# A Mamba and mixture-of-experts kernel: where the last batch's feed-forward up and down products stand in TensorE's order

## The diff under test

The up products of the last batch, with their Relus and Squares, are no longer issued in the third batch's body. In the last body, one up stands after each pair of heads where two downs stood; the expert product moves from the head of the body to between the halves of the output product; all 16 downs are issued at five points of `meanwhile`, from after the gated squares to after the slot tables. ScalarE's order in the last body, the copy of the first down half and VectorE's sum of it move accordingly.

```diff
@@ -268,6 +268,13 @@
                 body(b, False)
             body(LASTB, True)
 
+        def batches_held(eng, body):
+
+            with eng.Fori(0, LASTB - 1) as b:
+                body(b, False, False)
+            body(LASTB - 1, False, True)
+            body(LASTB, True, False)
+
         def x_tile(b, half):
             return x[:, bass.ds(b * HALF + half, 1), :].rearrange("p a d -> p (a d)")
 
@@ -645,25 +652,36 @@
             square(0, 2)
             square(0, 3)
 
-            def body(b, last):
+            def gate_square(b, n):
+                act.wait_ge(s["g_ready"], 2 * b + n + 1)
+                at = slice(2 * n, 2 * n + 2)
+                act.activation(gsq[:, at, :], g[:, at, :], ACT.Square).then_inc(s["gsq_ready"], 1)
+
+            def body(b, last, hold):
                 i = b + 1
+                if last:
+                    for q in range(3):
+                        relu(b, q)
+                        square(b, q)
+                    gate_square(b, 0)
+                    relu(b, 3)
+                    gate_square(b, 1)
+                    square(b, 3)
                 if not last:
                     copy_T(i, False)
                     decays(i)
-                act.wait_ge(s["base_stored"], 16 * (b + 1))
-                copy_down(b, 0)
-                if not last:
+                    act.wait_ge(s["base_stored"], 16 * (b + 1))
+                    copy_down(b, 0)
                     decays_out(i)
                     copy_down(b, 1)
                     decay_row(i, False)
-                for n in range(2):
-                    act.wait_ge(s["g_ready"], 2 * b + n + 1)
-                    at = slice(2 * n, 2 * n + 2)
-                    act.activation(gsq[:, at, :], g[:, at, :], ACT.Square).then_inc(s["gsq_ready"], 1)
+                    gate_square(b, 0)
+                    gate_square(b, 1)
                 if not last:
                     silu_z(i, 0)
                     scale_conv(i)
                     silu_z(i, 1)
+                if not last and not hold:
                     relu(i, 0)
                     relu(i, 1)
                     square(i, 0)
@@ -678,15 +696,18 @@
                 if not last:
                     act.wait_ge(s["h1T_ps"], b + 1)
                     act.copy(h1T.rearrange("p k t -> p (k t)"), tB[:, :]).then_inc(s["h1T_ready"], 1)
+                if not last and not hold:
                     relu(i, 2)
                     relu(i, 3)
                     square(i, 2)
                     square(i, 3)
-            batches(act, body)
+            batches_held(act, body)
 
 
             act.wait_ge(s["ex_in"], 1)
             act.activation(small[:, 1], small[:, 0], ACT.Exp).then_inc(s["ex_out"], 1)
+            act.wait_ge(s["base_stored"], 16 * BATCH)
+            copy_down(LASTB, 0)
 
             def round_w1(t, par, first):
 
@@ -850,7 +871,7 @@
             pe.wait_ge(s["gate_ready"], 1)
 
             BETWEEN = (2, 4, 4, 3)
-            MEANWHILE = (2, 1, 0, 5)
+            MEANWHILE = (4, 1, 3, 4, 4)
 
             def ffn_down(half, f):
                 ins = pe.matmul(pW[half][:, 0:D], tok(u, f, half), wdn[:, f, :], start=(f == 0), stop=(f == KU - 1))
@@ -861,7 +882,7 @@
 
             def meanwhile(j):
 
-                at = KU + sum(MEANWHILE[:j])
+                at = sum(MEANWHILE[:j])
                 for half, f in downs[at:at + MEANWHILE[j]]:
                     ffn_down(half, f)
 
@@ -881,17 +902,21 @@
                                     start=True, stop=True)
                 ins.then_inc(s["ssq_ps"], 1)
 
-            def body(b, last):
-                i = b + 1
+            def project_expert(b):
 
                 pe.wait_ge(s["relu_ready"], PAIRS * (b + 1))
                 for half in range(HALF):
                     ins = product(pW[half][:, D:2 * D], [(tok(xnT, k, half), wexp[:, k, :]) for k in range(KD)])
                 ins.then_inc(s["wexp_ps"], 1)
 
-
+            def body(b, last, hold):
+                i = b + 1
+
+                if not last:
+                    project_expert(b)
                 pe.wait_ge(s["xdt_ready"], HALF * (b + 1))
-                pe.wait_ge(s["sq_ready"], PAIRS * (b + 1))
+                if not last:
+                    pe.wait_ge(s["sq_ready"], PAIRS * (b + 1))
                 n = 0
                 if not last:
                     n = KU * HALF - sum(BETWEEN)
@@ -911,19 +936,23 @@
                         lo = (hd % 2) * HD
                         pe.matmul(yb[lo:lo + HD, at + P:at + SEQ], xdt[:, 1, hd * HD:(hd + 1) * HD],
                                   L[:, hd % RING, SEQ:SB], start=False, stop=True).then_inc(s["y_ps"], 1)
-                    more = 2 if last else BETWEEN[pair]
-                    for half, f in downs[n:n + more]:
-                        ffn_down(half, f)
-                    n += more
+                    if last:
+                        ffn_up(b, pair)
+                    else:
+                        for half, f in downs[n:n + BETWEEN[pair]]:
+                            ffn_down(half, f)
+                        n += BETWEEN[pair]
                     if pair == 0 and not last:
                         project_dt(i)
 
                 if last:
                     pe.wait_ge(s["g_ready"], 2 * b + 1)
                     out_product(pO_last, range(KI // 2))
+                    project_expert(b)
                     pe.wait_ge(s["g_ready"], 2 * (b + 1))
                     out_product(pO_last, range(KI // 2, KI)).then_inc(s["o_ps"], 1)
                     gated_squares(b)
+                    pe.wait_ge(s["sq_ready"], PAIRS * (b + 1))
                     meanwhile(0)
                 else:
                     pe.wait_ge(s["hT_ready"], KD * (i + 1))
@@ -935,15 +964,16 @@
                     pe.wait_ge(s["g_ready"], 2 * (b + 1))
                     pe.wait_ge(s["gate_used"], i + 1)
                     out_product(pO, range(KI)).then_inc(s["o_ps"], 1)
-                if not last:
+                if not last and not hold:
                     ffn_up(i, 0)
                     ffn_up(i, 1)
                     ffn_up(i, 2)
 
                 pe.wait_ge(s["h1_ready"], HALF * (b + 1))
                 to_channels(tB, h1).then_inc(s["h1T_ps"], 1)
+                if not last and not hold:
+                    ffn_up(i, 3)
                 if not last:
-                    ffn_up(i, 3)
                     state_gram(i)
                     pe.wait_ge(s["dat_ready"], i + 1)
                 if last:
@@ -955,7 +985,7 @@
                 ins.then_inc(s["lg_ps"], 1)
                 if not last:
                     x_by_token(i, b + 1)
-            batches(pe, body)
+            batches_held(pe, body)
 
 
 
@@ -967,6 +997,7 @@
             pe.matmul(tA[:, 0:N], ones[:], incl.rearrange("p e t -> p (e t)"), start=False, stop=True)
             product(tA[:, N:N + NE], [(ones[:], incl[:, :, TILES - 1])]).then_inc(s["rank_ps"], 1)
 
+            meanwhile(3)
             pe.wait_ge(s["vtab_ready"], 2)
             pe.wait_ge(s["at_ready"], 1)
             for n in range(2 * TILES):
@@ -975,7 +1006,7 @@
                 ins = pe.matmul(tB[:, 0:2 * MTA], atlane[:, n, :], vtab[:, n, :], start=(n == 0),
                                 stop=(n == 2 * TILES - 1))
             ins.then_inc(s["tab_ps"], 1)
-            meanwhile(3)
+            meanwhile(4)
 
             def slot_weights():
                 pe.wait_ge(s["wtab_ready"], 3)
@@ -1255,8 +1286,6 @@
                     ffn_stats(chain, b)
                 ve.wait_ge(s["gsq_ready"], 2 * (b + 1))
                 ve.tensor_reduce(gsum[:], gsq.rearrange("p c t -> p t c"), AX.X, ALU.add).then_inc(s["gsum_ready"], 1)
-                if last:
-                    ffn_sum(b, 0)
                 if not last:
                     ffn_norm(b)
                     ve.wait_ge(s["scaled_ready"], CT * (i + 1))
@@ -1414,6 +1443,7 @@
             ve.wait_ge(s["xf_ready"], HALF * BATCH)
             ve.wait_ge(s["ssq2_ready"], HALF * BATCH)
             residual(x[:, LASTB * HALF:TILES, :])
+            ffn_sum(LASTB, 0)
             ve.wait_ge(s["tile_ready"], 1)
             rest_of_w1(0, 0)
             x_T(0, 0)
```

## What the kernel has to compute

```python
xn = layernorm(x)
# branch A, over all four batches
h   = mamba2(rmsnorm(xn) * w) + xn           # 8 heads, scan over 256 tokens, gate by silu(z), rmsnorm, out product
xf  = rmsnorm(h) * w_moe
logits = xf @ gate_w.T                       # top 2 of 8 experts, softmax of the two
A   = h + sum over the 2 experts of weight * (silu(xf @ w1[e].T) @ w2[e].T)
# branch B
u   = square(relu(xn @ up_w))                # 256 -> 1024: "up"
y   = u @ down_w + (xn @ expert_weight) * (sum of the 2 largest of xn @ gate_w)   # 1024 -> 256: "down"
B   = layernorm(y) * gamma + beta
out = x + A + B
```

## Where the time went without the edit

| what | value |
|---|---|
| time, median of 3 runs | 348.16 us |
| time of the profiled execution | 348.7 us |
| its span | 346.7 us |
| TensorE (PE) busy | 301.9 us, 87% |
| VectorE (DVE) busy | 255.6 us, 74% |
| ScalarE (ACT) busy | 181.3 us, 52% |
| GpSimd (POOL) busy | 133.4 us, 38% |
| mean granted TensorE clock | 0.962 |

### Profiler output for the unedited kernel

One profiled execution on the slowest core, in us unless ns is written; L12 is line 12 of the kernel. 1 busy time (PEld: TensorE's weight loads), 2 busy tenths in 40 slices (PEclk: granted clock), 3 DMA queues, 4 the chain that ended last, 5 costly groups with the idle time before them and its releaser, 6 DMA issues.

```text
span 346.7 us, 6318 instructions
## 1 busy us (share of the span) xinstructions
PE 301.9 (87%) x1684; PEld 255.4 (74%) x1685; DVE 255.6 (74%) x528; ACT 181.3 (52%) x303; POOL 133.4 (38%) x192
## 2 busy tenths in 40 slices
PE   1999899998999899966736899999999999999970
PEld 1888588776887678753534678898889888998860
DVE  3288958497666967488769888878888888878860
ACT  1755633834735535620302766657765777567720
POOL 4440244305431154301103725665455364545531
PEclk9999999999998999999955999999999999999996
DMA  7929997310301003010690412232131213121221
GB/s 242 364 99 375 412 388 252 122 60 0 121 0 61 1 0 122 0 61 2 225 290 15 153 31 60 34 45 45 30 45 30 45 30 45 30 45 30 40 36 15
DMA packets 21980, 34.70 MB, mean 100 GB/s; under 512 B 1584, under 2 KB 17520, under 8 KB 21968
## 3 DMA queue, kind: packets, MB, share of 16 engines
q1 hardware_dynamic: 17984, 28.92, 24.0%
q0 software_dynamic: 3984, 5.64, 9.5%
HBM read 29.54 MB, written 5.01 MB: 100 GB/s over the span
## 4 chain that ended last, share of the span: by engine, by line
PE 68%; DVE 17%; ACT 5%; issue 4%; DMA 3%; POOL 1%; DVEq 0%; ACTq 0%; POOLq 0%
PE bank L754 32%; PE bank L1027 10%; PE bank L1036 8%; PE bank L1017 5%; DVE w2s L1212 4%; PE bank L856 4%; PE bank L872 3%; DVE w2s L1213 3%; DVE w2s L1219 2%; DMA xn<-xf_s,idx_in 2%; PE bank L908 1%; PE bank L993 1%; ACT w2s L626 1%; DVE w2s L1225 1%; DMA x<-in_x 1%
## 5 line engine op out<-in xcount | busy, mean ns | idle before, releaser
L754 PE MATMUL bank<-xhT,dense 128*128 128x256 f32 x272 | 63.6, 391 | 0.0
L754 PEld LDWEIGHTS bank<-xhT,dense 128*128 128x128 f32 x272 | 53.1, 198 | 7.9
L1377 DVE TENSOR_TENSOR w_lo<-w1s,w_hi 128x1024 fp32r<-128x1024 f32 x42 | 50.2, 1237 | 4.6 <-ACT w_hi L697 3.8
L697 ACT CAST w_hi<-w1s 128x1024 fp32r x42 | 42.0, 1048 | 10.6 <-DVE tile_ei L1360 9.4
L710 ACT CAST w_hi<-w2s 128x1024 fp32r x20 | 21.0, 1048 | 43.8 <-PE bank L1036 43.7
L517 POOL DMA_INDIRECT out<-xf,idx_out x19 | 31.1, 1639 | 30.3 <-DVE xf L1438 26.1
L1027 PE MATMUL bank<-w2s,xres_h1T 128*128 x160 | 38.1, 381 | 1.6 <-DVE xres_h1T L1392 0.9
L856 PE MATMUL bank<-dense,w2s 128*128 128x256 f32 x128 | 35.3, 414 | 0.0
L754 PE MATMUL bank<-w_hi,xT_hi 128*128 128x512 f32 x80 | 33.2, 416 | 1.0 <-DVE xT_lo L1368 0.9
L499 POOL DMA_INDIRECT xn<-xf_s,idx_in x23 | 26.2, 1139 | 19.5 <-POOL idx_in L496 13.1
L1027 PEld LDWEIGHTS bank<-w2s,xres_h1T 128*128 128x128 f32 x160 | 28.8, 190 | 5.1 <-issue 2.0
(11 more groups left out here) (201 smaller groups left out, 596.6 us busy)
## 6 DMA issues: line engine op xcount, KB each, us to landing
w1s<-in_w1T SPq DMA_DIRECT2D x8, 1024.0 KB, 15.6
w2s<-in_w2T SPq DMA_DIRECT2D x8, 1024.0 KB, 11.3
dense<-da_s SPq DMA_DIRECT2D x8, 512.0 KB, 4.4
dense<-in_in_projT SPq DMA_DIRECT2D x1, 1160.0 KB, 6.7
dense<-in_up SPq DMA_DIRECT2D x1, 1024.0 KB, 8.9
dense<-in_down SPq DMA_DIRECT2D x1, 1024.0 KB, 11.5
xf_s<-xf SPq DMA_DIRECT2D x4, 256.0 KB, 2.2
out<-sh SPq DMA_DIRECT2D x4, 256.0 KB, 2.4
```

Source lines behind the costliest of these rows:

```text
L697: act.copy(w1_hi[:, par:par + 1, k], w1s[:, bass.ds(e, 1), k]).then_inc(s["w1_hi_ready"], 1)
L754: ins = pe.matmul(out_, l, r, start=(n == 0), stop=(n == len(pairs) - 1))
L1377: ve.tensor_tensor(w1_lo[:, par:par + 1, k], w1s[:, bass.ds(e, 1), k], w1_hi[:, par:par + 1, k].bitcast(F32), ALU.subtract).then_inc(s["w1 ...
```

## A guess before measuring

It took waits moving between ScalarE (third batch's end), VectorE (heads) and VectorE's small steps (routing) as the bound. +1.9 and -1.2 gave +0.7 us; with part of a 4 us clock risk, it forecast 349.4 us, range 347.0 to 352.4.

## On the chip

Run time went up by 0.85%.

| what | before | changed |
|---|---|---|
| time, median of 4 runs each | 349.25 us (347.88 to 350.76) | 353.40 us (352.60 to 354.47) |
| ratio, with its 95% interval | | 1.0085 (1.0045 to 1.0124) |
| profiled execution, time and span | 348.7 us, 346.7 us | 352.6 us, 350.6 us |
| TensorE busy | 301.9 us | 304.7 us |
| mean granted TensorE clock | 0.962 | 0.954 |

What follows compares the result with a forecast made beforehand.

Steps and rivals of the forecast that it cites:

- ScalarE's squares of h1 and the heads start 1.6 us earlier: End of the third batch: with the ups held out, h1 squares start near 142.0, 1.6 us earlier, and so the last heads stage.
- the third up delays the fourth pair of heads by 0.85 us: Last heads stage: an up takes 1.8 us where two downs stood; after the third pair it delays the fourth by 0.85 us.
- the gated squares come 3.5 us later against their stage, 1.9 net: Behind the fourth pair of heads: TensorE's queue makes the gated squares 3.5 us later, less the 1.6 saved: +1.9 us.
- The queue term: Last up, output product halves and expert product between fourth pair and gated squares: 3.5 us later against their stage.
- the routing gives 1.2 us back: Routing: TensorE busy up to it may keep full clock through logits and rank products, about -1.2 us.
- the clock falls in the sparse stretch from 138.7 to 153 us: Third batch's end to the heads: half clock there would cost about 4 us more, near 353 us; a part was added.
- the likeliest case: Whole kernel: terms sum to +0.7 us, half clock in the sparse stretch left as a risk; within 1% 0.69.
- the downs fit the routing's gaps: Routing: the down products moved there fit TensorE's gaps; no cost was added for them.

## Review

### Why the prediction was right in its direction and too low in its sum

The main cause of the outcome, a ratio of 1.0085 (1.0045 to 1.0124), is TensorE's clock. Taking the ups out of the third batch left TensorE waiting 3.68 us for h1, the third batch's result of the Mamba block, and the granted clock was 0.50 from 142 to 154 us where it had been 1.00. With unread work on TensorE through that stretch (three ups and twice an expert product whose results nothing uses) the clock stayed at 1.00, the gated squares of the last batch (TensorE's last products ahead of the norm of its h1) came 3.25 us earlier, and the kernel took 349.64 us, a ratio of 0.9996 (0.9965 to 1.0026) to the kernel before. The second cause is a queue: the expert product, put between the halves of the output product, delays the gated squares by 1.73 us. Moved behind them alone, with the clock falling as in the changed kernel, it gave a ratio of 1.0062 (1.0023 to 1.0102), no clear gain. With both causes taken away the ratio was 0.9917 (0.9873 to 0.9961).

The points in turn, each counted from the third batch's `ssq`, the sum of squares on VectorE that is the last step ahead of what was changed. Times of single steps are from one profiled execution of each kernel:

- **Forecast: without the ups, ScalarE's squares of h1 and the heads start 1.6 us earlier.** Half right. The squares (3.22 to 1.55 us) and the logits (7.08 to 5.42) did. The heads began only 0.11 us earlier: the logits and the transposes behind them ran at half clock and took the rest. With the clock held, the heads began 1.65 us earlier.
- **Forecast: the third up delays the fourth pair of heads by 0.85 us.** Right: with the clock held, the lead of 1.65 us at the third pair is 0.80 at the fourth.
- **Forecast: the gated squares come 3.5 us later against their stage, 1.9 net.** With the clock held they were 1.56 us later than before. The queue term was 1.56 + 1.65 = 3.2 us and not 3.5. Of this the expert product is 1.73; the other 1.48 are the ups, which stayed in the way when the expert product was taken out, and used up nearly all of the 1.65 us won at the heads: the gated squares then came 0.17 us earlier than before.
- **Forecast: the routing gives 1.2 us back, as the clock stays full through logits and rank products.** Right in the profiled execution: the logits took 1.06 us instead of 1.72, and from the gated squares to the slots it was 16.10 us instead of 17.33.
- **Forecast as a risk, of which a part was added: the clock falls in the sparse stretch from 138.7 to 153 us, about 4 us more, near 353.** This is the step that failed, in its weight: the fall was no side case. The profile of the changed kernel shows it from 141 us, and so does that of the kernel with only the expert product moved behind the gated squares (0.53 from 142 to 154 us). The mean clock of the four runs, 0.950 to 0.954, does not tell it apart, as the kernel before had values from 0.944 to 0.966 too. The fall cost 3.25 us up to the gated squares: 1.55 ahead of the heads and 1.7 from the first pair on, where the first up took 3.20 us instead of 1.99. The size, forecast as about 4 us, was nearly right; the likeliest case should have held it. The forecast was 349.4 us; the median of the runs is 353.40, which lies over the range's end of 352.4, while the ratio on the 348.16 us known then gives 351.1, inside it.
- **Not forecast: the clock behind the routing.** After a routing at full clock, it fell at 188 us, was full again by 192 and fell a second time at 195, so that most of the first expert tile's products ran at half: 4.30 us from their start to the next tile's transposes instead of 3.55. With 0.26 us more from the slots to these products, this is 1.0 us. That it belongs to the change is not shown: the same stretch took 3.49 to 5.29 us in the six kernels made from it, one execution each.

Together, in the profiled pair: 1.56 + 3.25 - 1.23 + 1.01 = 4.6 us, of the 4.5 by which the ends of the spans differ when counted from `ssq`.

The Trainium skill, page "TensorE: Matmul & The Clock Gate", Part 1, describes this clock's gate as throttled by default and released by activity, with a half and a full level as the two states one sees. The traces agree on the levels: in stretches of 1 us the clock is 0.50 or 1.00, but for those in which it changes. Where it falls varies: in the changed kernel in the wait for h1 (at 141 us), with fewer unread products just behind the wait for the first pair of heads (at 152 us), and with the clock held up to there, at 175 us, while TensorE was at work on the downs.

The forecast that the downs fit the routing's gaps was right: with the ups in the third batch and only the downs moved, the ratio was 0.9986 (0.9962 to 1.0011).

### What to carry to other kernels

Work on TensorE that seems only in the way of another engine may also be what keeps its clock up. Before moving it, list the waits it leaves, price every product behind them at the half clock, and take that as the likeliest case where the stretch becomes mostly waiting; unread products in the gap are a cheap test. And products moved onto an engine that idles cost nothing only where they don't stand, in its program order, between the last input to arrive and the value that the next stage waits for. Here the expert product stood there, and cost 1.73 us.

### What the runs showed of the hardware

- The same order of work does not fix the clock. Up to the first pair of heads, the kernel with only the downs moved does on TensorE what the kernel before does, with the same wait of 3.12 us ahead of that pair. Before, the granted clock was 1.00 from 150 to 158 us, and the pair's first products took 0.65 us; there it was 0.77 from 150 to 154 us, then 0.50, and they took 1.12 us. What decides it these runs do not show.
- More work made a kernel faster: with 9.0 us of unread products added, the ratio went from 1.0085 to 0.9996, 3.1 us won.
- The Trainium skill, page "TensorE: Matmul & The Clock Gate", Part 4, says that the full clock does not engage for transposes. The traces differ: four float32 transposes of 128 by 128 took 0.60 us at clock 1.00 and 1.12 us at 0.50, so they ran at the clock that was granted. Whether transposes help to keep it up, no run here shows.
